# An fp32 linear layer with per-sequence low-rank adapters: how the adapters' first product is placed and summed, how the first tiles and the indices are loaded, and the order of the first half's vector work

### Which function is being tuned?

```python
def reference(x, idx, W, b, lora_As, lora_Bs):   # x (8,256,1024), W (1024,1024), A (32,1024,16), B (32,16,1024)
    base_out = jnp.einsum('bti,oi->bto', x, W) + b
    A = lora_As[idx]                              # idx (8,), one adapter for each sequence
    Bm = lora_Bs[idx]
    lora_h = jnp.einsum('bti,bir->btr', x, A)
    lora_out = jnp.einsum('btr,bro->bto', lora_h, Bm)
    return x + base_out + lora_out * 2.0
```

### Which lines change?

- In the second pair h of both chunks is computed in one go, into the banks g[3] and g[2]; A11B11 runs first in g[0] and g[1], then in g[2] and g[3], and S1T1 in one pass over all four h banks. The first pair keeps its form.
- `h_first` and `add_h` sum the four partial results in wider operations: one ScalarE operation of 64x512, one VectorE operation of 64x512, and two of 32x256, in place of two ScalarE and six VectorE operations of 32x256.
- The eight indices are loaded as one row on ScalarE's queue and spread over the partitions by one small matmul with ones. The warm-up matmuls read a constant of the program's and wait for no memset.
- The first weight tile is loaded in two halves on two queues; ScalarE and VectorE each convert half of the first x tile.
- In the first pair the first S2 is made on GpSimd; the sum of C11 comes behind the low part of T1; the second adapter product comes behind S3T3 in place of ahead of it; gathers and identity additions are interleaved.
- The last output tile is added and stored in two halves, on two queues.

```diff
         hq = sb("hq", [P, T])
         hs = sb("hs", [P, 2, N], F32R)
-        warm = sb("warm", [P, WARM_N], BF16)
-        idx_sb = sb("idx_sb", [P, BATCH], I32)
-        off_diag = sb("off_diag", [P, P], I32)
+        idx_sb = sb("idx_sb", [1, BATCH], I32)
+        idx_f = sb("idx_f", [1, BATCH])
         ident = sb("ident", [P, P])
         lane = sb("lane", [P, 1], I32)
         lane_r = sb("lane_r", [P, 1], I32)
...
             return slice(2 * row * Q, (2 * row + 1) * Q), slice(row * T, (row + 1) * T)
-        HP_BANK = (g[3], h[0])
+        HP_BANK = [(g[3], h[0])] + [(g[3], g[2])] * (SUPERS - 1)
+        LAST = (HALF - 1) * N
+        IDX_ALL = g[2][:, 0:BATCH]
         block = ctx.enter_context(nc.Block())
             for k in range(HALF):
                 load_x(0, B21, k)
-                load_w(1, k, a12(k))
-                if k == 1:
-                    sp.dma_start(idx_sb[:], idx.to_broadcast([P, BATCH])).then_inc(idx_loaded, 16)
+                if k == 0:
+                    sp.dma_start(a12(0)[:, SECOND], w[0, HALF, :, SECOND]).then_inc(w_loaded[1][0], 16)
+                else:
+                    load_w(1, k, a12(k))
             for k in range(HALF):
                 load_w(0, k, a11(k))
...
                         sp.wait_ge(ring_read, x_tile(s, S4B22, k) + 1)
                         load_x(s + 1, B22, k)
+            sp.wait_ge(h_read, 12 * SUPERS)
+            sp.dma_start(out[CHUNKS - 1, :, LAST:LAST + N // 2], fb[:, HALF - 1, FIRST]).then_inc(fb_stored[HALF - 1], 16)
             for j in range(HALF):
                 sp.wait_ge(fa_stored[j], SUPERS * 3 * 16)
...
                 nc.gpsimd.tensor_tensor(b_raw[:, 0:HALF * P], b_raw[:, 0:HALF * P], b_raw[:, HALF * P:], ALU.subtract
                                         ).then_inc(b_diffed, 1)
-            pool.wait_ge(at_made, 3)
-            gather_a(0, 0)
-            gather_b(0, 0)
-            pool.wait_ge(ident_made, 1)
-            for k in range(HALF):
+            def make_s2(i):
+                pool.wait_ge(s1_done, i + 1)
+                pool.wait_ge(w_hi_done[A11B11], 2 * i + 2)
+                pool.wait_ge(w_lo_done[A11B11], 2 * i + 2)
+                nc.gpsimd.tensor_tensor(a11(PAIRS[i]), a21(PAIRS[i]), a11(PAIRS[i]), ALU.subtract).then_inc(s2_done, 1)
+            def add_identity_11(k):
                 pool.wait_ge(w_loaded[0][k], 16)
                 nc.gpsimd.tensor_tensor(diagonal(a11, k), diagonal(a11, k), ident[:], ALU.add).then_inc(a11_added, 1)
-            for k in range(HALF):
+            def add_identity_22(k):
                 pool.wait_ge(w_loaded[3][k], 16)
                 nc.gpsimd.tensor_tensor(diagonal(a22, k), diagonal(a22, k), ident[:], ALU.add).then_inc(a22_added, 1)
-            gather_a(0, 1)
+            pool.wait_ge(idx_loaded, 16)
+            nc.gpsimd.tensor_copy(idx_f[:], idx_sb[:]).then_inc(idx_made, 1)
+            pool.wait_ge(at_made, 3)
+            gather_a(0, 0, 0)
+            gather_a(0, 0, 1)
+            pool.wait_ge(ident_made, 1)
+            add_identity_11(0)
+            gather_b(0, 0)
+            add_identity_11(1)
+            add_identity_11(2)
+            gather_a(0, 1, 0)
+            add_identity_11(3)
+            gather_a(0, 1, 1)
+            for k in range(HALF):
+                add_identity_22(k)
             gather_b(0, 1)
-            pool.wait_ge(hq_first, ROWS + 1)
+            pool.wait_ge(x_lo_done[S1T1], 2)
+            make_s2(0)
+            pool.wait_ge(g_read, HALF)
             diff_b(0)
             for s in range(1, SUPERS):
-                gather_a(s, 0)
-                gather_a(s, 1)
+                for c in range(2):
+                    for row in range(ROWS):
+                        gather_a(s, c, row)
                 gather_b(s, 0)
                 gather_b(s, 1)
                 diff_b(s)
...
                 nc.scalar.activation(b_rows[:, c, :], b_raw[:], ACT.Copy, scale=sign[:, 0:1]).then_inc(b_signed, 1)
             def h_first(s, c):
-                act.wait_ge(hp_done, 2 * s + c + 1)
-                if 2 * s + c >= 1:
-                    act.wait_ge(hs_lo_done, ROWS * (2 * s + c))
-                for row in range(ROWS):
-                    rows, tokens = own(row)
-                    nc.scalar.activation(hq[rows, :], HP_BANK[c][0:Q, tokens], ACT.Copy, scale=SCALING
-                                         ).then_inc(hq_first, 1)
+                n = 2 * s + c
+                act.wait_ge(hp_done, n + 1)
+                if n >= 1:
...
                 for j in range(HALF):
                     act.wait_ge(fa_stored[j], (s * 3 + 2) * 16)
                     biased(s, j, fa, 16 * s + 12 + j + 1, HALF + j)
-            for k in range(HALF):
+            act.dma_start(a12(0)[:, FIRST], w[0, HALF, :, FIRST]).then_inc(w_first_loaded, 16)
+            act.dma_start(idx_sb[:], idx).then_inc(idx_loaded, 16)
+            act.wait_ge(x_loaded[B21][0], 16)
+            nc.scalar.activation(x_high(0, A12B21, 0)[:, FIRST], x_source(A12B21, 0)[:, FIRST], ACT.Copy
+                                 ).then_inc(x_hi_done[A12B21], 1)
+            for k in range(1, HALF):
                 act.wait_ge(x_loaded[B21][k], 16)
                 high_x(0, A12B21, k)
             for k in range(HALF):
             hs_high(0, 0)
             act.wait_ge(s1_done, 1)
             high_w(S1T1, PAIRS[0])
+            fh(0, 0)
             act.wait_ge(t1_done, 1)
             high_x(0, S1T1, PAIRS[0])
             act.wait_ge(s1_done, 2)
             high_w(S1T1, PAIRS[1])
-            fh(0)
+            for j in range(1, HALF):
+                fh(0, j)
             act.wait_ge(t1_done, 2)
             high_x(0, S1T1, PAIRS[1])
             h_first(0, 1)
+            act.wait_ge(s2_done, 1)
+            high_w(S2T2, PAIRS[0])
             act.wait_ge(t2_done, 1)
             high_x(0, S2T2, PAIRS[0])
-            act.wait_ge(s2_done, 1)
-            high_w(S2T2, PAIRS[0])
-            hs_high(0, 1)
+            act.wait_ge(s2_done, 2)
+            high_w(S2T2, PAIRS[1])
             act.wait_ge(t2_done, 2)
             high_x(0, S2T2, PAIRS[1])
-            act.wait_ge(s2_done, 2)
-            high_w(S2T2, PAIRS[1])
-            b_sign(0, 1)
+            hs_high(0, 1)
             act.wait_ge(t3_done, 1)
             high_x(0, S3T3, PAIRS[0])
             act.wait_ge(s3_done, 1)
...
+            b_sign(0, 1)
...
-                fh(s)
+                h_first(s, 1)
+                for j in range(HALF):
...
             def low_w(p, k):
                 last = k.stop - 1 if isinstance(k, slice) else k
-                dve.wait_ge(w_hi_done[p], w_made(p, last))
+                dve.wait_ge(w_hi_done[p], w_hi_made(p, last))
                 if p == A22T4:
...
                                                ).then_inc(b_split, 1)
             def add_h(s, c):
-                c2 = 2 * s + c
-                dve.wait_ge(hp_done, c2 + 1)
-                for q in (1, 2, 3):
-                    for row in range(ROWS):
-                        rows, tokens = own(row)
-                        if q == 1:
-                            dve.wait_ge(hq_first, c2 * ROWS + row + 1)
-                        else:
-                            dve.wait_ge(hq_added, c2 * 6 + (q - 2) * ROWS + row + 1)
-                        nc.vector.scalar_tensor_tensor(out=hq[rows, :], in0=HP_BANK[c][q * Q:(q + 1) * Q, tokens],
-                                                       scalar=SCALING, in1=hq[rows, :], op0=ALU.mult, op1=ALU.add
-                                                       ).then_inc(hq_added, 1)
+                n = 2 * s + c
+                dve.wait_ge(hw_first, n + 1)
+                nc.vector.scalar_tensor_tensor(out=hw[:], in0=HP_BANK[s][c][2 * Q:4 * Q, :], scalar=SCALING, in1=hw[:],
+                                               op0=ALU.mult, op1=ALU.add).then_inc(hp_read, 1)
...
-                    dve.wait_ge(h_done, 12 * s + 8 + j + 1)
-                    dve.wait_ge(g_read, 16 * s + 4 + j + 1)
-                    nc.vector.tensor_tensor(fb[:, j, :], h[j][:], fb[:, j, :], ALU.add).then_inc(h_read, 1)
+            def c12(s, j, tokens=ALL):
+                dve.wait_ge(h_done, 12 * s + 8 + j + 1)
+                dve.wait_ge(g_read, 16 * s + 4 + j + 1)
+                nc.vector.tensor_tensor(fb[:, j, tokens], h[j][:, tokens], fb[:, j, tokens], ALU.add
+                                        ).then_inc(h_read, 1)
             dve.wait_ge(off_diag_made, 1)
...
+                                          ).then_inc(w_hi_done[A12B21], 1)
+                    dve.wait_ge(x_first_done, 1)
+                else:
+                    dve.wait_ge(w_loaded[1][k], 16)
+                    nc.vector.tensor_copy(w_high(A12B21, k), a12(k)).then_inc(w_hi_done[A12B21], 1)
                 low_x(0, A12B21, k)
                 low_w(A12B21, k)
-                if k == 1:
-                    dve.wait_ge(idx_loaded, 16)
```

(147 more changed lines are left out.)

44 lines of the change are left out of this document (30 added, 14 removed).

### What did one profiled run look like?

The page is one execution under the profiler, slowest core; times in us unless marked ns, Lnnn a source line. Parts: engine busy times, 40 slices in busy tenths (PEclk is TensorE's granted clock), DMA queues, the critical chain, the costliest instruction groups (busy, mean ns, idle before and its releaser), DMA issues.

```text
span 179.6 us, 2290 instructions
## 1 busy us (share of the span) xinstructions
PE 174.7 (97%) x852; PEld 137.8 (77%) x852; DVE 117.4 (65%) x151; ACT 73.2 (41%) x99; POOL 24.8 (14%) x28
## 2 busy tenths in 40 slices
PE   7999999999999999999999999999999999999992
PEld 5786786667886887888888778768788888888881
DVE  4777999999999999922381257099990275620023
ACT  3318529406529499252422021750520735326000
POOL 1074348284020000000003200000000000000000
PEclk9999999999999999999999999999999999999999
DMA  6899992462003060998068200015000000604106
GB/s 173 292 395 386 390 387 87 172 209 91 0 0 117 0 231 8 277 331 317 9 232 248 108 0 0 4 47 187 2 0 0 4 0 0 235 0 175 62 0 234
DMA packets 12779, 24.28 MB, mean 135 GB/s; under 512 B 1760, under 2 KB 1760, under 8 KB 12768
## 3 DMA queue, kind: packets, MB, share of 16 engines
q1 hardware_dynamic: 11808, 20.98, 33.4%
q0 software_dynamic: 960, 3.15, 5.0%
HBM read 15.74 MB, written 8.39 MB: 134 GB/s over the span
## 4 chain that ended last, share of the span: by engine, by line
PE 66%; DVE 19%; issue 5%; DMA 3%; ACT 3%; POOL 2%; SPq 1%; DVEq 0%; ACTq 0%
PE g L723 12%; PE g L719 12%; PE g L727 12%; PE h L719 8%; PE h L727 8%; PE h L723 8%; DVE x_lo L506 4%; DVE hq L583 3%; DMA w_raw<-w 3%; DVE w_lo L495 2%; PE h L732 2%; DVE w_raw L513 1%; DVE x_sb L547 1%; DVE fa L598 1%; DVE w_raw L518 1%
## 5 line engine op out<-in xcount | busy, mean ns | idle before, releaser
L332 ACT ACTIVATE x_hi<-x_sb 128x1024 fp32r<-128x1024 f32 (+1 forms) x32 | 30.3, 950 | 49.1 <-PE h L719 12.1
L506 DVE TENSOR_TENSOR x_lo<-x_sb,x_hi 128x1024 fp32r<-128x1024 f32 (+1 forms) x20 | 20.8, 1044 | 17.6 <-ACT x_hi L332 17.3
L719 PE MATMUL g<-x_hi,w_hi 128*128 128x512 f32 x96 | 31.5, 396 | 0.1
L727 PE MATMUL g<-x_hi,w_lo 128*128 128x512 f32 x96 | 30.6, 390 | 0.0
L506 DVE TENSOR_TENSOR x_over<-x_sb,x_hi 128x1024 fp32r<-128x1024 f32 x12 | 14.7, 1223 | 12.9 <-ACT x_hi L332 12.9
L719 PEld LDWEIGHTS g<-x_hi,w_hi 128*128 128x128 f32 x96 | 17.8, 188 | 5.6 <-issue 1.0
L723 PE MATMUL h<-x_lo,w_hi 128*128 128x512 f32 x64 | 20.8, 391 | 0.3 <-DVE x_lo L506 0.3
L719 PE MATMUL h<-x_hi,w_hi 128*128 128x512 f32 x64 | 21.0, 394 | 0.0
L727 PEld LDWEIGHTS g<-x_hi,w_lo 128*128 128x128 f32 x96 | 18.0, 188 | 3.8
L723 PE MATMUL g<-x_lo,w_hi 128*128 128x512 f32 x64 | 20.9, 392 | 0.0
L727 PE MATMUL h<-x_hi,w_lo 128*128 128x512 f32 x64 | 20.7, 390 | 0.0
(11 more groups left out here) (67 smaller groups left out, 239.3 us busy)
## 6 DMA issues: line engine op xcount, KB each, us to landing
x_sb<-x SPq DMA_DIRECT2D x32, 256.0 KB, 5.2
out<-fa SPq DMA_DIRECT2D x24, 256.0 KB, 2.2
w_raw<-w SPq DMA_DIRECT2D x16, 256.0 KB, 6.9
out<-fb SPq DMA_DIRECT2D x8, 256.0 KB, 2.0
a_raw<-lora_a,a_at POOLq DMA_INDIRECT x8, 3.5
b_raw<-lora_b,b_at POOLq DMA_INDIRECT x4, 6.2
idx_sb<-idx SPq DMA_DIRECT2D x1, 4.0 KB, 4.8
bias_sb<-bias SPq DMA_DIRECT2D x1, 4.0 KB, 10.6
```

The costliest lines, as they stand in the source:

```text
L332: nc.scalar.activation(x_high(s, p, k), x_source(p, k), ACT.Copy).then_inc(x_hi_done[p], 1)
L506: nc.vector.tensor_tensor(x_low(s, p, k), x_source(p, k), x_high(s, p, k).bitcast(F32), ALU.subtract).then_inc(x_lo_done[p], 1)
L719: return nc.tensor.matmul(bank[j][:], w_high(p, k)[:, j * P:(j + 1) * P], x_high(s, p, k), start=start, stop=False, skip_group_check=p in ...
L727: return nc.tensor.matmul(bank[j][:], w_low(p, k)[:, j * P:(j + 1) * P], x_high(s, p, k), start=False, stop=(k == HALF - 1), skip_group_ch ...
```

### How long did it take before?

| what | value |
|---|---|
| time, median of 3 runs (lowest to highest) | 180.74 us (180.59 to 180.82) |
| the profiled execution: its own time / its span | 181.42 us / 179.6 us |
| TensorE busy, share of the span | 174.7 us, 97% |
| VectorE / ScalarE / GpSimd busy | 117.4 / 73.2 / 24.8 us |
| granted TensorE clock, mean of the span | 0.999 |
| VectorE busy from 18 to 54 us of the span | 35.22 of 36 us |
| VectorE busy from 54 to 80 / from 80 to 104 us | 23.63 of 26 / 8.78 of 24 us |
| four 128x512 matmuls: start at 47.11, the next four at 48.01, the next at 48.92 us | 0.227 us a matmul |
| the second pair: from the first matmul of its first product to the start of the last matmul | 91.99 to 175.97 us |
| one `h_of` in the second pair, start to the start of the next product | 102.80 to 104.66 us |
| ScalarE's first instruction, a table load: start, duration | 0.73 us, 1.28 us |
| HBM read / written | 15.74 / 8.39 MB |

### What happened to the run time?

Run time went down by 0.89%.

| what | before | after |
|---|---|---|
| time, median of 6 runs each (lowest to highest) | 180.84 us (180.59 to 181.62) | 179.44 us (179.21 to 179.62) |
| ratio after / before, 95% interval | | 0.9911, 0.989 to 0.9932 |
| the profiled execution: its time / its span | 181.42 / 179.6 us | 179.62 / 177.7 us |
| TensorE / VectorE busy | 174.7 / 117.4 us | 173.7 / 113.3 us |
| VectorE busy from 18 to 54 us | 35.22 us | 33.11 us |

What follows compares the result with a forecast made beforehand. TensorE, busy 97% of the span, was taken to bound the kernel. Gains of 0.4 (start), 1.3 (first pair), 0.2 (second pair) and 0.1 us (tail) summed to 2.0 us, so 178.7 us, between 177.7 and 180.0.

Steps and rivals of the forecast that it cites:

- The first pair: TensorE's waits in the first pair, set by VectorE: 1.3 us gained of 1.6, VectorE reaching S3T3 some 4 us sooner.
- the three waits: TensorE in the first pair: about 0.3 us at h of chunk 1, 0.32 at S1T1's low part, 0.7 at S3T3.
- The start: Before the first product: weight halves on two queues and no memset ahead of the warm-up start it 0.4 us earlier.
- The second pair: In the second pair: one switch to h less and no split S1T1 give 0.2 us.
- The tail: At the last output tile: two sums with more overhead against a shorter last store, 0.1 us gained.
- The way to slower: Late loads behind ScalarE's table load, small matmul holding TensorE, late S2 or S3T3 half: 181.5 us; slower given 0.06.

### Why was the prediction right on the whole, and where it was not?

**Main cause.** The kernel was faster by 0.9% (179.44 us, ratio 0.9911, interval 0.989 to 0.9932) because the sums of the four partial results of h became wider. Put alone into the kernel before, they gave 179.59 us where before took 181.16 in the same runs (0.9925, 0.9901 to 0.9949), almost the whole. VectorE had to finish low parts and block sums in time for TensorE in the first pair. One of the old operations, 32x256, took 0.42 us (0.45 from start to start), and one of 64x512, with four times the elements, 0.69 us; one of these and two of 32x256 do the work of the six. Per chunk the sums took 1.8 to 1.9 us in place of 2.7, and VectorE came earlier to each later step: with the wide sums alone the low part of T1 was ready at 36.3 us where it had been at 38.0, and TensorE asks at 37.5; 0.90 of these 1.7 us are the sums' of chunk 0, the rest differed between the two executions. At S3T3 the copies of the product banks, which ScalarE makes once VectorE has given it T3, began at 53.02 us in place of 55.54, and TensorE's 0.9 us of waiting there was gone.

The Trainium skill, "VectorE: DVE Perf Modes", section "The TRN2 errata — SBUF-src ops pay a fixed extra latency per instruction", gives an fp32 `tensor_tensor` add as (N + 151) / 0.96 ns and says of operands in SBUF that many small tiles pay the fixed part each time. The trace agrees, also for these sums with one operand in PSUM: 0.42 us for one of N = 256 and 0.69 for one of N = 512, where the formula gives 0.424 and 0.691.

**The first pair, predicted 1.3 us gained of 1.6.** Right that TensorE's waits there were the reserve and that VectorE sets them (at S3T3 by way of ScalarE, which the prediction did not name), and nearly right in size: the two profiled executions show 1.75 us; that is an upper side, as the profiled execution of before took 181.42 us against a median of 180.84, and where in the kernel those 0.6 us lie the runs do not say.

The reserve itself was read too low at two places and too high at one: the three waits that the prediction lists add up to 1.3 us, not to its 1.6; by distances between starts, above steps of 0.227 us, S1T1's wait was 0.49 us and not 0.32, that around S3T3 0.90 and not 0.7, and of the 0.3 ahead of h of chunk 1 0.09 is TensorE's switch to h, which stays. It had VectorE reach S3T3 some 4 us sooner; the first low part there began at 50.35 us in place of 54.53, 4.2 sooner, though with the wide sums alone 2.5 were enough.

Three details were off. First, the prediction lumped wide sums, S2 on GpSimd and moved adapter work together. The runs part them: with the first pair's old order and everything else changed the kernel took 179.08 us, no slower than with the new order, and TensorE had no wait left in that pair; the new order kept one of 0.26 us at S2T2's low part. So the part of the forecast that rested on the new order was not needed. With the new order and narrow sums it took 180.09 us. Either remedy ends the waits at S1T1 and S3T3, so they do not add. Second, the sums were put at 1.5 us a chunk and took 1.8 and 2.1 in the changed kernel's first pair. Third, the wait around h of chunk 1 was put down to a bank copy alone; a part of it was a late gather: before, a weight load waited 0.5 us for it and the 32 matmuls took 2.10 us where they take 1.86 after the change, with the gathers interleaved. With the wide sums alone that wait stays (0.6 us on a weight load, 2.18 us for the 32).

**The start, predicted 0.4 us gained.** Wrong, the step that failed. In the two profiled executions the first product started at 5.65 us in place of 5.32. Its operands were ready at 4.88 us, 0.3 sooner than before (5.18), but TensorE's queue was not: 20 warm-up matmuls up to 5.13 us, then the matmul that spreads the indices up to 5.65. The warm-up could come forward only from 1.06 to 0.77 us, 0.29 and not 0.4, and the prediction left the small matmul out of its sum, though it named it as a way to slower; it took 0.52 us here. No run shows a gain of 0.4, but how much the start lost is not sure either: in five profiled kernels with the new opening the first product started between 4.97 and 5.65 us, in two with the old one at 5.07 and 5.32. The new start put alone into the kernel before took 181.46 us against 181.16, ratio 1.0031 (1.0014 to 1.0049), but there a tile of x also landed late for h of chunk 0, which does not happen in the changed kernel. With indices by broadcast and all else as changed the kernel took 179.11 us in place of 179.44, within the intervals of the two ratios.

**The second pair, predicted 0.2 us gained.** Right in kind, too small: the traces show 0.48 us. With the pair in its old form and all else as changed the kernel took 179.83 us, 0.39 more by the medians and 0.34 by the traces of the second pair. One switch of TensorE from the products to h and back costs 0.09 us before h, 0.12 in the first two matmuls behind it, and 0.13 because two groups of 32 matmuls take 1.86 us each where one of 64 takes 3.59. A further 0.12 us was a wait for a low part in S2T2, absent with wide sums in either form.

**The tail, predicted 0.1 us gained.** From the start of the last matmul to the end of the span were 3.63 us and are 3.53. It was not tested by itself, but in every profiled kernel with the old tail it is 3.61 to 3.64 us, and in every one with the new tail 3.53 to 3.58.

**The way to slower.** ScalarE's table load did not go ahead of its two loads: they were issued at 0.74 and 1.18 us, the table load came at 1.75. The small matmul did hold up TensorE, by 0.52 us. S3T3 waited for nothing.

**The sum.** 2.0 us were predicted and 1.4 measured by the medians. Of the steps, the start is the one that lacks: 0.4 us gained were forecast, and by the traces 0.43 were lost; the second pair gave 0.28 more than forecast, so two misses offset each other in part.

### What carries over to other kernels?

Where the bounding engine waits only now and then for a helper that is nearly always busy, count the helper's small operations: fewer and wider ones, here 0.8 us saved a chunk, moved the whole kernel by 0.8%, while its busy share hardly changed (35.22 and 35.01 of 36 us). Ask also which engine stands between the two: at S3T3 VectorE was late, ScalarE waited for it, and TensorE's wait names ScalarE. Of several remedies for the same waits, each alone may end them; try the simplest alone before reordering. An instruction put on the bounding engine's queue to save a transfer elsewhere belongs in the sum with its own time, and operands that are ready earlier gain nothing while something else stands in front of them in that queue.

### What did the runs show of the hardware?

The first product's start is not the same in kernels whose opening is the same: 5.65 us in the changed kernel, 4.97 with narrow sums, 5.33 with the first pair's old order, 5.65 with the second pair's old form and 5.65 with the new start alone. The 20 warm-up matmuls of 256 columns took 4.26 us in the kernel before, 0.213 each, which is 1.2 columns a nanosecond, the lower level of 1.2 GHz, while the products of 512 columns that follow take 0.227 each, 2.3 columns a nanosecond, near the upper level of 2.4 GHz. In the changed kernel the 20 took 4.36 us up to the small matmul, in the kernel with narrow sums 3.89, so there the last of them ran faster. The granted clock in the profile's rows reads 1.00 in all of it, and ahead of the warm-up TensorE had done nothing. The matmul of the indices took 0.52 us where the warm-up had taken 4.36 us, and 0.31 where it had taken 4.25 or 3.89. So a single profiled execution can put a kernel 0.7 us off at its start, more than most terms of this sum.

The Trainium skill, "TensorE: Matmul & The Clock Gate", section "Wait — 56ns, not 53.3ns?", gives the distance between starts as N / 1.2 GHz on the cold array, 0.213 us for 256 columns; the trace agrees with 0.213.
